# Attention phase: softmax weights in three rounded terms over a standing context, sums by a block of ones

### What does this kernel compute?

```python
qh = (q @ Wq).reshape(B, N, NUM_HEADS, HEAD_DIM).transpose(0, 2, 1, 3)   # 16 heads of 64
kh = (kv @ Wk)...; vh = (kv @ Wv)...                                     # kv: 64 rows of width 64
scores = jnp.einsum('bhnd,bhmd->bhnm', qh, kh) * scale
attn = jax.nn.softmax(scores, axis=-1)
out = jnp.einsum('bhnm,bhmd->bhnd', attn, vh)
out = out.transpose(0, 2, 1, 3).reshape(B, N, INNER)
return out @ Wo + bo
```

### What was edited?

The exponents are kept in f32 (PT32), and split into a high part (PTH, ScalarE) and a low part (PTL, GpSimd). The context is split in the same way once for each chunk (SH, SL). TensorE now loads the context and moves the weights of 8 head pairs (512 columns): for each batch three products (SH PTH, SL PTH, SH PTL), and two with a block of ones (ones2) as the loaded operand, which leave each sum in 64 rows. The result comes out already turned, so the transposes are gone. VectorE takes the reciprocal of the whole 128x512 block of sums into O32 and multiplies the product by it; ScalarE rounds that to OH and GpSimd subtracts to OL. The pv stage of a tile comes after the scores of the next. The statistics of a chunk are taken one chunk ahead and no longer all in chunk 0, the two last loads of the second layer's weights move to the next phase, and half of the rounded queries (QB) move from GpSimd to ScalarE.

```diff
-            st_v = sb(p1, "st_v", [P, CT, BPT, 2, DC + 1])
+            ones2 = sb(p1, "ones2", [P, 2, S], f32r)
...
-                PT = sb(st1, "PT", [P, HP, P])
-                On = sb(st1, "On", [P, HEADS, HD])
+                PTH, PTL = ([sb(st1, f"{n}{q}", [P, HP, P], f32r) for q in range(2)] for n in ("PTH", "PTL"))
+                PT32 = gates.wide
+                SH, SL = (sb(st1, n, [P, CT * BPT, P], f32r) for n in ("SH", "SL"))
+                O32 = sb(st1, "O32", [P, BPT, HP, S])
                 OH, OL = (sb(st1, n, [P, HP, CW], f32r) for n in ("OH", "OL"))
-                aT = sb(st1, "aT", [P, CW])
+                aT = O32[:, 0, :, :].rearrange("p h q -> p (h q)")
                 one = sb(st1, "one", [P, 1, 1])
...
-                GRP = [(0, 3), (3, 6), (6, HP)]
-
-                QB_ACT, QB_DVE, QB_POOL = (1, 5), (3, 7), (0, 2, 4, 6)
-
-                def pv_item(c, j):
-                    return O0 + c * ON + 3 * j
+                QB_ACT, QB_DVE, QB_POOL = (1, 5, 3, 7), (3, 7), (0, 2, 4, 6)
...
-                    turned = (0, 2, 6, 12) if more else (0, 2, 4, 6)
+                    spread = (0, 2, 6, 10) if more else (0, 2, 4, 6)
...
                         do("scoresT", j, t, 2 * j, c, r - 1)
-                        if first:
-                            do("first stats", 2 + j, 0, 0, 0)
                         if j:
-                            do("turn", j - 1, r, turned[j - 1], c)
+                            do("pv", j - 1, o, BPT * (j - 1), c, r + spread[j - 1])
                         elif not first:
                             do("back", 0, o, -1, c - 1)
                         if j == CT - 1:
                             break
-                        for g in range(3):
-                            do("pv", j, o, 3 * j + g, c)
-                            if j and g == 0:
-                                do("turn low", j - 1, r, turned[j - 1], c)
                         if j == 0 and not first:
                             do("stats", 0, o, -1, c - 1)
+                        if more and j == 0:
+                            do("next stats", 0, 0, 0, c + 1)
                         if more and j == 1:
                             do("norm", 0, 1 if first else r + 5 - RN, 0, c + 1)
                         if more and j == 2:
                             do("normT", 0, r, 4, c + 1)
                         do("maxT", j + 1, a, 3 * j + 5, c)
+                        if j:
+                            do("o split", j - 1, o, BPT * (j - 1), c)
                         if not more:
                             do(("e_norm", "e_constants", "e_turn")[j], 0, a, 11, c)
-                    for g, heads in enumerate(((1, 3), (0, 5), (2, 7, 4))):
-                        do("pv", 3, o, 9 + g, c)
-                        if g == 0:
-                            do("turn low", 2, r, turned[2], c)
-                        if more:
-                            for h in heads:
-                                query(h)
-                            if g == 0:
-                                do("ctxT", 0, r, 8, c + 1)
-                        else:
-                            do(("e_logits", "e_compare", "e_ties")[g], 0, a, 11, c)
-                    do("turn", 3, r, turned[3], c)
-                    do("turn low", 3, r, turned[3], c)
-                    if not more:
+                    do("o split", 2, o, BPT * 2, c)
+                    if more:
+                        do("ctxT", 0, r, 8, c + 1)
+                        for h in (1, 3):
+                            query(h)
+                    else:
+                        do("e_logits", 0, a, 11, c)
+                        do("e_compare", 0, a, 11, c)
+                    do("pv", 3, o, BPT * 3, c, r + spread[3])
+                    if more:
+                        query(0)
+                    do("o split", 3, o, BPT * 3, c)
+                    if more:
+                        for h in (5, 2, 7, 4, 6):
+                            query(h)
+                        do("ctx split", 0, 0, 0, c + 1)
+                    else:
+                        do("e_ties", 0, a, 11, c)
                         do("e_ranks", 0, a, 11, c)
-                    if more:
-                        query(6)
-
-                    do("project", 0, o, 12, c, r + turned[3] + 1)
-                    if first:
-                        do("first stats", 6, 0, 0, 0)
+
+                    do("project", 0, o, 8, c)
...
                             elif stage == "pv":
-                                g = k - 3 * j
-                                h0, h1 = GRP[g]
-                                if g == 0:
-                                    pe.wait_ge(s_stv[j], 32 * (c + 1))
-                                T.wait_read(pe, T0 + c * TN + 2 * j + (h1 > 4))
-                                O.wait_free(pe, n)
-                                for h in range(h0, h1):
-                                    for b in range(BPT):
-                                        ins = pe.matmul(O.bank(k)[b * S:(b + 1) * S, (h - h0) * 130:(h - h0 + 1) * 130],
-                                                        PT[:, h, b * S:(b + 1) * S],
-                                                        st_v[:, j, b, :, :].rearrange("p a c -> p (a c)"),
-                                                        start=True, stop=True, skip_group_check=True)
-                                ins.then_inc(O.full, 1)
-                            elif stage == "turn":
-                                O.wait_read(pe, pv_item(c, j) + 2)
-                                for i in range(2):
-                                    R.wait_free(pe, n + i)
-                                    for q in range(4):
-                                        h = 4 * i + q
-                                        ins = pe.transpose(R.bank(k + i)[:, q * P:(q + 1) * P],
-                                                           On[:, 2 * h:2 * h + 2, :].rearrange("p a c -> p (a c)"), ident[:, :])
-                                    ins.then_inc(R.full, 1)
+                                if j == 0:
+                                    pe.wait_ge(s_sl, c + 1)
+                                pe.wait_ge(s_ptl, 2 * (c * CT + j) + 2)
+                                for b in range(BPT):
+                                    q, u = slice(b * S, (b + 1) * S), j * BPT + b
+                                    hi, lo = PTH[j % 2][:, :, q], PTL[j % 2][:, :, q]
+                                    both = ones2[:, :, :].rearrange("p a c -> p (a c)")
+                                    to = O.bank(k + b)[:, :].rearrange("p (h q) -> p h q", h=HP)
+                                    O.wait_free(pe, n + b)
+                                    pe.matmul(to, SH[:, u, :], hi, start=True, stop=False)
+                                    pe.matmul(to, SL[:, u, :], hi, start=False, stop=False)
+                                    pe.matmul(to, SH[:, u, :], lo, start=False, stop=True).then_inc(O.full, 1)
+                                    to = R.bank(b)[:, :].rearrange("p (h q) -> p h q", h=HP)
+                                    R.wait_free(pe, needs + b)
+                                    pe.matmul(to, both, hi, start=True, stop=False)
+                                    pe.matmul(to, both, lo, start=False, stop=True).then_inc(R.full, 1)
                             elif stage == "project":
                                 if j == 0:
-                                    R.wait_read(pe, needs - 1)
+                                    pe.wait_ge(s_ol, CT * BPT * (c + 1))
...
+                            elif stage == "o split":
+                                for b in range(BPT):
+                                    O.wait_read(act, n + b)
+                                    act.copy(OH[:, :, j * P + b * S:j * P + (b + 1) * S], O32[:, b, :, :]).then_inc(s_oh, 1)
...
+                            elif stage == "ctx split":
+                                act.wait_ge(s_stt, 32 * (c + 1))
+                                if not (isinstance(c, int) and c == 0):
+                                    act.wait_ge(O.full, pv_done(c - 1, CT - 1))
+                                act.copy(SH[:, :, :], st_t[:, :, :]).then_inc(s_sh, 1)
...
                             elif stage == "scoresT":
+                                m = 2 * (c * CT + j)
+                                if not (isinstance(m, int) and m == 0):
+                                    act.wait_ge(s_ptl, m)
+                                    act.sem_inc(s_held_a, 1)
                                 for i in range(2):
                                     T.wait_full(act, n + i)
-                                    act.activation(PT[:, 4 * i:4 * i + 4, :].rearrange("p h c -> p (h c)"),
-                                                   T.bank(k + i)[:, :], ACT.Exp).then_inc(T.free, 1)
```

(153 more changed lines are left out.)

30 lines of the change are left out of this document (14 added, 16 removed).

### What does the profiler show before the change?

How to read it: one execution, slowest core, us unless ns; L and a number is a source line. 1 busy time by engine, 2 the same in 40 slices (tenths; PEclk the granted TensorE clock), 3 DMA queues, 4 the chain that set the end, 5 groups by cost and what they waited for, 6 DMA issues and landing times. The chain is left out here.

```text
span 1107.4 us, 20703 instructions
## 1 busy us (share of the span) xinstructions
PE 1024.4 (93%) x6287; PEld 808.3 (73%) x6287; DVE 840.7 (76%) x1768; ACT 579.3 (52%) x1081; POOL 595.2 (54%) x526
## 2 busy tenths in 40 slices
PE   6799999999998799999999999999979999999665
PEld 4677777777776687877878787878858888887333
DVE  4887667667666566777676867777769999999996
ACT  4244235235233465655555656565545555555686
POOL 6153253253240156565656565655639999998542
PEclk9999999999999899999999999999989999999899
DMA  8700000000000123222222222223100000000001
GB/s 207 203 23 20 6 14 19 5 14 19 6 5 1 67 81 102 72 90 68 87 74 84 70 84 68 95 58 105 49 1 0 2 0 0 0 0 1 11 28 39
DMA packets 72438, 51.89 MB, mean 47 GB/s; under 512 B 38420, under 2 KB 57110, under 8 KB 72390
## 3 DMA queue, kind: packets, MB, share of 16 engines
q1 hardware_dynamic: 72310, 51.04, 15.8%
q10 hardware_dynamic: 80, 0.26, 0.1%
HBM read 49.04 MB, written 2.24 MB: 46 GB/s over the span
## 5 line engine op out<-in xcount | busy, mean ns | idle before, releaser
L1136 POOL TENSOR_TENSOR act<-act,WB 128x512 f32<-128x512 f32 (+1 forms) x176 | 227.2, 1293 | 182.9 <-ACT act L1098 182.8
L1169 DVE TENSOR_TENSOR HL<-bank,HH 128x512 fp32r<-128x512 f32 x192 | 132.6, 690 | 104.3 <-ACT HH L1103 100.8
L1103 ACT CAST HH<-bank 128x512 fp32r<-128x512 f32 x192 | 112.6, 586 | 111.8 <-DVE bank L1165 102.8
L794 POOL TENSOR_TENSOR QB<-QH,one 128x512 bf16<-128x512 f32 x60 | 61.1, 1044 | 173.3 <-ACT QH L726 173.2
L1098 ACT ACTIVATE act<-bank 128x512 f32<-128x512 f32 x192 | 115.2, 600 | 60.8 <-PE bank L1039 54.8
L1165 DVE TENSOR_TENSOR bank<-bank,act 128x512 f32<-128x512 f32 x192 | 132.7, 691 | 9.9 <-POOL act L1136 6.8
L1554 ACT ACTIVATE HH<-bank 128x512 fp32r<-128x512 f32 x128 | 76.7, 599 | 80.4 <-PE bank L1496 79.0
L1321 POOL TENSOR_TENSOR masked<-same,chl 128x512 fp32r<-128x512 f32 x64 | 84.1, 1314 | 18.1 <-DVE same L1312 18.1
L1616 DVE SCALAR_TENSOR_TENSOR HL<-bank,HH 128x512 fp32r<-128x512 f32 x128 | 83.3, 679 | 2.3 <-ACT HH L1554 2.1
L649 PE MATMUL bank<-st_v,PT 128*64 128x130 f32 x1024 | 74.0, 281 | 11.8 <-DVE On L870 9.7
L1593 POOL TENSOR_TENSOR acc<-acc,part 128x512 f32<-128x512 f32 x56 | 78.7, 1405 | 6.8 <-DVE part L1624 6.5
(11 more groups left out here) (253 smaller groups left out, 2601.5 us busy)
## 6 DMA issues: line engine op xcount, KB each, us to landing
WB<-wmem SPq DMA_DIRECT2D x64, 256.0 KB, 3.1
WB<-wmem SPq DMA_DIRECT2D x32, 170.0 KB
st_t<-in_ctx SPq DMA_DIRECT2D x16, 128.0 KB, 2.6
st_v<-in_ctx SPq DMA_DIRECT2D x64, 32.0 KB, 2.1
nat<-in_L_ffn_W SPq DMA_DIRECT2D x4, 512.0 KB
nat<-in_itok_BxS2xS SPq DMA_DIRECT2D x16, 128.0 KB, 3.6
nat<-in_ctx SPq DMA_DIRECT2D x16, 128.0 KB, 6.3
out<-X SPq DMA_DIRECT2D x8, 256.0 KB, 2.3
```

Of the source, the lines that this page charges most:

```text
L1103: act.copy(HH[0:m, v % HD, :], U2.bank(v)[0:m, :]).then_inc(s_hi, 1)
L1136: pool.tensor_tensor(act1[0:m, v % HD, :], act1[0:m, v % HD, :], WB[0:m, s % SLOTS, :], ALU.mult).then_inc(s_gated, 1)
L1169: dve.tensor_tensor(HL[0:m, v % HD, :], U2.bank(v)[0:m, :], raw(HH[0:m, v % HD, :]), ALU.subtract).then_inc(U2.free, 1)
```

### What were the times without the change?

| what | value |
|---|---|
| time, median of 3 runs | 1109.91 us (1108.32 to 1111.7) |
| the profiled execution | 1109.14 us, span 1107.4 us |
| TensorE busy over the span | 1024.4 us (93%) |
| VectorE busy | 840.7 us (76%) |
| ScalarE busy | 579.3 us (52%) |
| GpSimd busy | 595.2 us (54%) |
| granted TensorE clock, mean | 0.981 |
| steady chunks of the attention phase | about 41.5 us each, from about 71 to 320 us |

### What happened to the run time?

Slower: a run takes 18.0% more time than it did.

The changed kernel takes 1309.55 us (median of 4 runs, 1305.8 to 1313.45) against 1110.14 us: 1.180 times as long, 95% interval 1.176 to 1.184, or 199 us more.

What follows compares the result with a forecast made beforehand. The prediction took VectorE to become the attention phase's limit, at 50.6 us of work and about 53.5 us a chunk: 75 us over six chunks, some 15 more for first and last, giving 1200 us, range 1160 to 1236.

Steps and rivals of the forecast that it cites:

- The cost of one: VectorE, attention phase: a reciprocal over 128x512 takes about 3.5 us, at 7 ns for each element; eight take 28 us.
- VectorE's work in a chunk: Attention chunk: 15.1 us stay, plus 5.5 multiplies, 2 statistics and 28 reciprocals, 50.6 us in a chunk of 41.
- The added statistics: VectorE, attention chunk: the next chunk's statistics add an estimated 2 us.
- With some 3 us of waits at the turn from queries to projection a chunk takes about 53.5 us: Attention chunk: VectorE's 50.6 us plus some 3 us of waits set its length, 12.5 us more than before.
- Six steady chunks: Attention phase: the six chunks in steady form, each 12.5 us longer, add 75 us.
- some 15 more: First and last attention chunks, part of which is slack or other work: together some 15 us longer.
- it loses about 4 us of work in a chunk: TensorE, attention chunk: 32 transposes (4.3 us) go; 40 wide products cost about the same as 128 short ones (9.3 us).
- The forecast of the other side: Attention phase: wide reciprocals stream in 0.7 us, TensorE stays the limit, saving about 4 us per chunk; about 1080 us; faster 0.1.

### Why was the prediction right in its direction and wrong in its size?

**The main cause.** The sums now come as 512 columns for each batch, and VectorE takes the reciprocal of all of them: 64 reciprocals of 128x512 at 3323 ns, 210.1 us, where 96 narrow ones had taken 17.6 us. With VectorE copies of 688 ns in their place, and all else of the change kept, the kernel took 1147.9 us, so the length of the reciprocals, with the waits and the lower clock that follow from it, makes 162 of the 199 us. The other 38 us are the new order's own. The cost of one had been forecast as 3.5 us from two narrow reciprocals (174 ns for four elements, 188 ns for six, so 7 ns each); it is 3.32 us, 6.5 ns each. The Trainium skill, page "VectorE: DVE Perf Modes", section "First, the fixed hardware budget", says that the reciprocal is an iterated division with a repeat count of 8 on the same pipe; the trace agrees in kind, a reciprocal of 128x512 taking 3323 ns and a copy of the same block 688 ns.

**VectorE's work in a chunk.** Forecast 50.6 us, measured 50.86. That it is so close is partly luck: the eight reciprocals took 26.3 us and not 28, and small instructions made up for it. The added statistics took some 2.5 us instead of 2, and the small instructions of 128x16 that round the maxima and take their low part 3.0 us in a chunk instead of 1.8.

**The step that failed: "With some 3 us of waits at the turn from queries to projection a chunk takes about 53.5 us".** VectorE idled 12.5 us in each chunk of 41.5 before; the forecast kept some 3 us of that, as if the new work would fill the rest. It idled 14.8 to 16.7 us after, and a chunk took 65.6 to 67.6 us. Six steady chunks so cost about 151 us (399.7 against 248.5) and not 75. By name, a chunk's waits of VectorE are 4.1 us for TensorE's maxima, 1.5 for the result turned back, 3.4 for what ScalarE rounds first, and 4.3 to 6.3 for the sums. The first three are as long with copies in place of the reciprocals: the length of VectorE's work does not touch them.

Two runs show that the idle time took up little of the work. With half of each reciprocal replaced by a copy a chunk took 54.6 us and VectorE idled 14.1 us. With eight pairs of 256-column reciprocals added to each chunk of the kernel before, and nothing else changed, a chunk rose from 41.5 us to between 64.3 and 68.0 us, and the kernel to 1313.4 us. The engines follow one order of stages and pass a few banks round: VectorE waits for TensorE's maxima, sums and projection, TensorE for VectorE's reciprocals, multiplies and low parts. What is put on VectorE at this place in the order comes nearly whole on top. No run put the work at another place, where VectorE waits.

**The first and the last chunk.** Forecast "some 15 more". Measured 21.8 us up to the end of the first chunk, 19.4 us in the last (58.59 against 39.24 us), and 4.2 us behind it, 45 in all. The reciprocals are the cause here too: with copies in their place the stretch up to the end of the first chunk was 0.6 us longer than in the kernel before, and the last chunk 0.2 us shorter.

**TensorE.** Forecast: it loses about 4 us of work in a chunk. With the reciprocals replaced by copies, in a chunk at full clock, it was busy 37.12 against 39.59 us: 2.5 us less. This gave nothing back, as that chunk took 44.8 us. The forecast of the other side, 1080 us with a reciprocal as cheap as a multiply, was wrong too: with a copy of 0.69 us in its place the kernel took 1147.9 us, 38 us more than before. The new order of stages has longer waits of its own; how much each of its parts adds was not separated. The traces name two that the kernel before lacks: a wait for GpSimd's OL before O32 can be written again (2.3 us in a chunk of the run with copies), and the next chunk's statistics standing between two maxima, where TensorE waits 1.9 us.

**What was not in the sum: the clock.** Before, the steady chunks ran at a granted clock of 1.00. In the changed kernel TensorE stands still for some microseconds while VectorE is at its reciprocals, and the clock of a chunk is 0.77 to 0.87. Products of 512 columns from the timeline of the changed kernel (start, duration):

```profile
240.56 0.39 PE L643 MATMUL bank<-PTH,SL 128*128 128x512 f32 x1
240.79 0.39 PE L644 MATMUL bank<-PTL,SH 128*128 128x512 f32 x1
...
250.68 0.80 PE L642 MATMUL bank<-PTH,SH 128*128 128x512 f32 x1 [4.03 <-DVE O L885]
251.27 0.63 PE L643 MATMUL bank<-PTH,SL 128*128 128x512 f32 x1
251.69 0.63 PE L644 MATMUL bank<-PTL,SH 128*128 128x512 f32 x1
252.12 0.63 PE L647 MATMUL bank<-PTH,ones 128*128 128x512 f32 x1
```

And the stretches of the wait and behind it (columns as above: length, the five engines' busy time, the granted clock):

```profile
246.00:251.00 5.00, 0.97 (x10) 0.77 (x10) 5.00 (x4) 0.34 (x1) 1.92 (x5) 0.84 0.00 0
251.00:262.00 11.00, 6.53 (x18) 4.25 (x18) 10.93 (x11) 4.08 (x10) 4.99 (x4) 0.50 0.00 0
```

The first products follow each other at 0.23 us, the level of 2.4 GHz. After a wait of 4.03 us, in a stretch at a granted clock of 0.50, they follow at 0.43 us, the level of 1.2 GHz. The Trainium skill, page "TensorE: Matmul & The Clock Gate", section "What's actually happening", describes a gate that sets the array's clock by how busy it has been; the trace agrees.

What the clock costs can be estimated from chunks that do the same work. Between 0.87 and 0.77 a chunk grew from 65.66 to 67.59 us, and with copies for reciprocals between 1.00 and 0.93 from 44.84 to 47.76 us. Between the two forms of the changed kernel the wait for the sums is what grew, from 4.3 to 6.3 us; with copies at full clock it was 2.8 us. By this estimate the clock adds 1.5 to 3.5 us to a chunk of the changed kernel, out of the 21 to 23 us by which that chunk is longer than the one with copies at full clock. The low clock follows from long VectorE work and not from the new order: with the reciprocals added to the kernel before it was 0.77 to 0.84. No run holds the clock while VectorE's work grows, so its share stays an estimate.

### What carries over to other kernels?

The idle time of an engine that is not the fullest is not by itself room for new work. In a loop where engines hand a few buffers round, see whether its waits end by an engine that itself waits for this one; if they do, count work added in that place nearly one for one (here 21.7 us of longer instructions gave 20 to 23 us of chunk, and 26.3 us added to the kernel before gave 22.8 to 26.5). Price a reciprocal before the layout repeats its values: here each sum is inverted 64 times over, and no run took the reciprocals ahead of the repeating, which is the variant left to try. Two narrow ones of different width gave its price within some 5%. A wait that was taken away here, by an earlier release of a bank, moved to the next place: with the sums' banks freed early the kernel took 1303.3 us, with each tile's first product's bank freed early 1323.2 us, against 1309.55 us.

### What did the runs show of the hardware?

Beside the reciprocal (3323 ns for 512 columns, from a bank or from on-chip memory alike, and 1746 for 256), very small VectorE instructions grew long while GpSimd worked. In the kernel before the subtraction of 128x16 that makes the low part of the negated maxima took 208 ns on average, in the changed kernel 434 ns. Two such cases, from the timelines of the changed kernel:

```profile
240.62 2.50 POOL L806 TENSOR_TENSOR PTL<-WT,PTH 128x512 fp32r<-128x512 f32 x2 [2.19 <-ACT PTH L751]
...
242.41 0.74 DVE L871 CAST nmb<-nm 128x16 bf16<-128x16 f32 x1
...
251.35 2.52 POOL L800 TENSOR_TENSOR OL<-O,OH 128x512 fp32r<-128x512 f32 x2 [3.25 <-ACT OH L731]
...
252.70 1.21 DVE L873 TENSOR_TENSOR nmb<-nm,nmb 128x16 bf16<-128x16 f32 x1
```

The subtraction took 1.21 us where others took 0.17, and the conversion 0.74; each ended when GpSimd's instruction did. The Trainium skill, page "GPSIMD Engine Reference", section "1. Specifications", says that GpSimd shares its interfaces to on-chip memory with VectorE, and contends with it for instructions in a two-port performance mode or with two inputs there. The trace agrees for the subtraction, which has two such inputs. The reciprocal in place, with one input there, did not grow (3323 ns). The conversion has one input as well; whether it ran in such a mode no run shows.
